# Attention stage of a transformer layer: router with a stationary gate in column strips, and per-sequence mixing as four 64x64 tiles

### What does this kernel compute?

```
x = x + attention(lora(x))                      # (64, 64, 512)
w = weights[conditions]                         # one 64x64 matrix for each sequence
xf = einsum('bct,bcd->bdt', x, w)               # mixing of the 64 tokens of a sequence
router = xf.reshape(-1, 512) @ gate_w.T         # 8 experts
gate   = sigmoid(xf @ shared_gate_w.T)          # a ninth column
... experts (top 2 of 8) and a shared expert on xf, added to x
```

### Which lines change?

The mixing is done as four matmuls of a 64x64 stationary matrix against 256 columns, one for each sequence and half of the features; they write the two PSUM banks `OB` and `XB`. The zero half of the old block-diagonal matrix is no longer there. The mixed rows are kept in another layout, so each unit's store to memory is two transfers of 1 KB pieces in place of one of 2 KB rows. In the router the gate, padded to 32 columns, is stationary, and each of the four feature chunks goes to a column strip of its own with 128 moving columns. The four partial results are copied by ScalarE to `router_parts`; a later step, `turn_router`, turns them with one transpose and adds the four parts on VectorE into the logits.

```
 B, T, D = 64, 64, 512
 N = B * T
 KD = D // P
+GP = 32
+HALF = D // 2
 H, DH = 16, 32
 ADAPTERS, RANK = 8, 16
 E, TOPK, FE = 8, 2, 352
...
         for u in range(UNITS):
             if u:
                 steps.append(("load", u))
-            steps.extend([("norm", (u, 0)), ("norm", (u, 1)), ("wo", u - 1)])
+            steps.extend([("norm", (u, 0)), ("turn_router", u - 2), ("norm", (u, 1)), ("wo", u - 1)])
             if u < UNITS - 1:
                 steps.append(("scores", u + 1))
             steps.extend([("PT", (u, 0)), ("PT", (u, 1)), ("mix", u - 1)])
...
             begin(u + 1, 1, "soft")
             steps.extend([("mixT", u - 1), ("PV", u), ("router", u - 1), ("oT", u)])
             begin(u + 1, 1, "exp")
-        steps.extend((kind, UNITS - 1) for kind in ("wo", "mix", "mixT", "router"))
+        steps.extend([("turn_router", UNITS - 2)] + [(kind, UNITS - 1) for kind in ("wo", "mix", "mixT", "router", "turn_router")])
         return steps
 
     for u in range(UNITS):
         steps.append(("load", u))
+        of("turn_router", u - 2)
         steps.append(("scores", u))
         steps.append(("soft", (u, 0)))
         steps.append(("exp", (u, 0)))
...
         w_lo = {n: sb(f"{n}_lo", [P, KD, D], F32R) for n in names}
         A_hi, A_lo = sb("A_hi", [P, KD, P], F32R), sb("A_lo", [P, KD, P], F32R)
         B_hi, B_lo = sb("B_hi", [P, D], F32R), sb("B_lo", [P, D], F32R)
-        gate = sb("gate", [P, KD, E + 1])
         raw = keep["rows"][0:2]
         x_hi, x_lo = sb("x_hi", [P, KD, BLK], F32R), sb("x_lo", [P, KD, BLK], F32R)
         h_hi, h_lo = sb("h_hi", [P, KD, BLK], F32R), sb("h_lo", [P, KD, BLK], F32R)
...
         PT = [sb(f"PT{i}", [P, KD, P]) for i in range(2)]
         o_hi, o_lo = sb("o_hi", [P, KD, P], F32R), sb("o_lo", [P, KD, P], F32R)
         x1 = [sb(f"x1_{i}", [P, D]) for i in range(2)]
-        xf = sb("xf", [P, D])
+        xf = sb("xf", [P, 2, HALF])
         xfT = sb("xfT", [P, KD, P])
-        mixw = [sb(f"mixw{i}", [P, P]) for i in range(2)]
+        mixw = [sb(f"mixw{i}", [P, T]) for i in range(2)]
+        parts = sb("router_parts", [P, P])
+        xa_hi, xa_lo = sb("xa_hi", [P, BLK], F32R), sb("xa_lo", [P, BLK], F32R)
         cos, sin = sb("cos", [P, T]), sb("sin", [P, T])
         causal = sb("causal", [P, T])
         ident = keep["ident"]
         cond = sb("cond", [1, B], I32)
-        lidx = sb("lidx", [P, B], I32)
-        lidf = sb("lidf", [P, B])
+        lidx = parts[:, 0:B].bitcast(I32)
+        lidf = parts[:, B:2 * B]
         lmask = sb("lmask", [P, B])
         owner, scal = sb("owner", [P, 1]), sb("scal", [P, 1])
         rmax, sums, rinv = sb("rmax", [P, 2, H // 2]), sb("sums", [P, 2, H // 2]), sb("rinv", [P, 2, H // 2])
         xa_f = rot[0]
-        xa_hi, xa_lo = sb("xa_hi", [P, BLK], F32R), sb("xa_lo", [P, BLK], F32R)
+        gate = sb("gate", [P, KD, GP])
 
         SB = ctx.enter_context(nc.psum_tensor("score_banks", [P, 4, 512], F32))
-        ps = [ctx.enter_context(nc.psum_tensor(f"ps{i}", [P, 512], F32)) for i in range(4)]
-        DB, OB, XB = ps[0:2], ps[2], ps[3]
+        DB = [ctx.enter_context(nc.psum_tensor(f"ps{i}", [P, 512], F32)) for i in range(2)]
+        OX = ctx.enter_context(nc.psum_tensor("ps_ox", [P, 2, 512], F32))
+        OB, XB = OX[:, 0, :], OX[:, 1, :]
 
         s_const = sem("const_loaded")
         s_lora = sem("lora_const_loaded")
...
         s_mw = [sem(f"mix_weights_loaded{i}") for i in range(2)]
         s_x1st = [sem(f"x1_stored{i}") for i in range(2)]
         s_mix, s_xfe, s_mixT, s_xfTe = sem("mix_done"), sem("xf_copied"), sem("mixT_done"), sem("xfT_copied")
-        s_turn, s_shuffle = sem("buffer_turn"), sem("shuffle_turn")
-        s_rt, s_rte = sem("router_done"), sem("logits_copied")
+        s_turn, s_shuffle, s_mixgo = sem("buffer_turn"), sem("shuffle_turn"), sem("mix_turn")
+        s_rt, s_rtp, s_rtt, s_rte = sem("router_done"), sem("router_parts_copied"), sem("router_turned"), sem("logits_copied")
         s_xfst, s_xfTst = sem("xf_stored"), sem("xfT_stored")
 
         WLOADS = [("A", a["A_T"].rearrange("(k p) m -> p k m", p=P), A_hi, A_lo),
...
                     sp.dma_start(x1[j][:], a["x"][bass.ds(g * P, P), :]).then_inc(s_xt[j], 16)
                     for m in range(2):
                         c = sp.value_load(cond[0:1, bass.ds(g * 2 + m, 1)], min_val=0, max_val=a["mix_w"].shape[0] - 1)
-                        sp.dma_start(mixw[j][m * T:(m + 1) * T, m * T:(m + 1) * T],
+                        sp.dma_start(mixw[j][m * T:(m + 1) * T, :],
                                      a["mix_w"][bass.ds(c, 1), :, :].rearrange("o c d -> (o c) d")).then_inc(s_mw[j], 16)
 
                 def wo(jj, q, u):
...
                 def mix(jj, q, u):
                     g = unit(jj, q, u)
                     sp.wait_ge(s_xfe, unit(jj, q, u, 1, 1))
-                    sp.dma_start(a["xf"][bass.ds(g * P, P), :], xf[:]).then_inc(s_xfst, 16)
+                    for h in range(2):
+                        sp.dma_start(a["xf"][bass.ds(g * P, P), h * HALF:(h + 1) * HALF].rearrange("(s t) j -> t s j", t=T),
+                                     xf[h * T:(h + 1) * T, :, :]).then_inc(s_xfst, 16)
 
                 def mixT(jj, q, u):
                     g = unit(jj, q, u)
...
                 run(sp, {"preload": preload, "xload": xload, "load": load, "wo": wo, "mix": mix, "mixT": mixT})
                 for s in s_x1st:
                     sp.wait_ge(s, 16 * (NT // 2))
-                sp.wait_ge(s_xfst, 16 * NT)
+                sp.wait_ge(s_xfst, 32 * NT)
                 sp.wait_ge(s_xfTst, 16 * NT)
 
             @block.scalar
...
                 def mix(jj, q, u):
                     act.wait_ge(s_mix, unit(jj, q, u, 1, 1))
                     positive(act, s_mixT, unit(jj, q, u))
-                    positive(act, s_xfst, unit(jj, q, u, 16))
-                    act.activation(xf[:], XB[:], ACT.Copy).then_inc(s_xfe, 1)
+                    positive(act, s_xfst, unit(jj, q, u, 32))
+                    act.activation(xf[:], OX[:, :, 0:HALF], ACT.Copy).then_inc(s_xfe, 1)
 
                 def mixT(jj, q, u):
                     act.wait_ge(s_mixT, unit(jj, q, u, 1, 1))
...
                     positive(act, s_xfTst, unit(jj, q, u, 16))
                     act.activation(xfT[:].rearrange("p c k -> p (c k)"), XB[:], ACT.Copy).then_inc(s_xfTe, 1)
 
+                def router(jj, q, u):
+                    act.wait_ge(s_rt, unit(jj, q, u, 1, 1))
+                    act.activation(parts[:], XB[:, 0:P], ACT.Copy).then_inc(s_rtp, 1)
+
                 run(act, {"weights": weights, "xsplit": xsplit, "dense": dense, "exp": exp, "PT": PTc, "oT": oT,
-                          "mix": mix, "mixT": mixT})
+                          "mix": mix, "mixT": mixT, "router": router})
 
             @block.gpsimd
             def _(pool):
                 nc.gpsimd.memset(xfT[:], 0.0).then_inc(s_zero, 1)
-                for m in mixw:
-                    nc.gpsimd.memset(m[:], 0.0).then_inc(s_zero, 1)
                 pool.wait_ge(s_wlo, max(i for i, k in enumerate(STAGE_OF) if k >= 2) + 1)
                 nc.gpsimd.memset(V[:], 0.0).then_inc(s_vzero, 1)
 
...
 
                 def mix(jj, q, u):
                     pe.wait_ge(s_x1, unit(jj, q, u, 1, 1))
-                    if isinstance(jj, int) and jj == 0 and q == 0 and u == 0:
-                        pe.wait_ge(s_zero, 3)
                     pe.wait_ge(s_mw[u % 2], unit_half(jj, q, u, 32) + 32)
-                    pe.matmul(XB[:], mixw[u % 2][:], x1[u % 2][:], start=True, stop=True).then_inc(s_mix, 1)
+                    pe.sem_inc(s_mixgo, 1)
+                    for h in range(2):
+                        for m in range(2):
+                            rows = slice(m * T, (m + 1) * T)
+                            mm = pe.matmul(OX[h * T:(h + 1) * T, m, 0:HALF], mixw[u % 2][rows, :],
+                                           x1[u % 2][rows, h * HALF:(h + 1) * HALF], start=True, stop=True)
+                    mm.then_inc(s_mix, 1)
 
                 def mixT(jj, q, u):
                     pe.wait_ge(s_xfe, unit(jj, q, u, 1, 1))
-                    for c in range(KD):
-                        mm = pe.transpose(XB[:, c * P:(c + 1) * P], xf[:, c * P:(c + 1) * P], ident[:])
+                    turned = XB.rearrange("p (h k s t) -> p h k s t", h=2, k=2, s=2)
+                    for k in range(2):
+                        for m in range(2):
+                            mm = pe.transpose(turned[:, :, k, m, :], xf[:, m, k * P:(k + 1) * P], ident[:])
                     mm.then_inc(s_mixT, 1)
 
                 def router(jj, q, u):
                     pe.wait_ge(s_xfTe, unit(jj, q, u, 1, 1))
                     for c in range(KD):
-                        mm = pe.matmul(XB[:, 0:E + 1], xfT[:, c, :], gate[:, c, :], start=(c == 0), stop=(c == KD - 1))
```

(29 more changed lines are left out.)

### What does the profiler show before the change?

The page is one execution under the profiler, slowest core; times in us unless marked ns, Lnnn a source line. Parts: engine busy times, 40 slices in busy tenths (PEclk is TensorE's granted clock), DMA queues, the critical chain, the costliest instruction groups (busy, mean ns, idle before and its releaser), DMA issues. The chain is left out here.

```text
span 2016.9 us, 34853 instructions
## 1 busy us (share of the span) xinstructions
PE 1911.5 (95%) x11900; PEld 1595.1 (79%) x11901; DVE 890.3 (44%) x1586; ACT 534.6 (27%) x899; POOL 512.6 (25%) x613
## 2 busy tenths in 40 slices
PE   7999998999999978999999999999989999999997
PEld 5777776777777756888888888888879888989996
DVE  5775767676676674652121212222132333323321
ACT  3232222322222233311111111111132333323332
POOL 2341322314040400016530000000004444444443
PEclk9999999999999998999999999999999999999999
DMA  5021111121121233211020101011035555444443
GB/s 161 27 70 60 62 55 55 54 67 61 57 65 54 70 119 116 89 63 40 25 65 1 62 0 62 0 63 65 33 132 106 117 109 116 88 102 78 77 77 58
DMA packets 70854, 140.26 MB, mean 70 GB/s; under 512 B 16258, under 2 KB 17154, under 8 KB 70626
## 3 DMA queue, kind: packets, MB, share of 16 engines
q1 hardware_dynamic: 52770, 101.47, 15.0%
q0 software_dynamic: 17984, 37.38, 10.7%
HBM read 86.05 MB, written 52.83 MB: 69 GB/s over the span
## 5 line engine op out<-in xcount | busy, mean ns | idle before, releaser
L947 PE MATMUL pt<-xb_hi,s_hi 128*128 128x512 f32 x704 | 275.2, 391 | 6.9 <-DVE s_lo L1106 6.9
L948 PE MATMUL pt<-xb_lo,s_hi 128*128 128x512 f32 x704 | 274.9, 390 | 0.0
L949 PE MATMUL pt<-xb_hi,s_lo 128*128 128x512 f32 x704 | 274.7, 390 | 0.0
L1122 DVE TENSOR_TENSOR hidden<-hidden,pt 128x512 f32<-128x512 f32 x88 | 60.5, 688 | 451.0 <-ACT hidden L893 450.9
L1335 PE MATMUL pu<-e_hi,xgT_hi 128*128 (+1 forms) x568 | 192.7, 339 | 3.1 <-DVE xgT_lo L1415 3.1
L893 ACT ACTIVATE hidden<-pt 128x512 f32<-128x512 f32 x88 | 52.6, 598 | 509.9 <-PE pt L949 509.9
L1337 PE MATMUL pu<-e_hi,xgT_lo 128*128 (+1 forms) x568 | 186.6, 329 | 0.0
L1336 PE MATMUL pu<-e_lo,xgT_hi 128*128 (+1 forms) x568 | 185.6, 327 | 0.0
L947 PEld LDWEIGHTS pt<-xb_hi,s_hi 128*128 128x128 f32 x704 | 132.8, 189 | 34.6 <-issue 7.0
L1430 DVE TENSOR_TENSOR e_hT_lo<-pu,e_hT_hi 128x384 fp32r<-128x384 f32 x71 | 39.5, 557 | 263.9 <-ACT e_hT_hi L1312 263.9
L949 PEld LDWEIGHTS pt<-xb_hi,s_lo 128*128 128x128 f32 x704 | 132.7, 188 | 27.7
(11 more groups left out here) (226 smaller groups left out, 3995.6 us busy)
## 6 DMA issues: line engine op xcount, KB each, us to landing
e_raw<-in_expert_w SPq DMA_DIRECT2D x14, 704.0 KB, 4.8
big<-in_shared_w SPq DMA_DIRECT2D x11, 768.0 KB, 4.4
x<-in_x SPq DMA_DIRECT2D x32, 256.0 KB, 3.0
x_rows<-x SPq DMA_DIRECT2D x32, 256.0 KB, 2.1
xf_rows<-xf SPq DMA_DIRECT2D x32, 256.0 KB, 2.0
xf_T<-xfT SPq DMA_DIRECT2D x32, 256.0 KB, 2.0
rows<-xf_T SPq DMA_DIRECT2D x32, 256.0 KB, 4.2
x1s<-x_rows SPq DMA_DIRECT2D x32, 256.0 KB, 5.1
```

The costliest lines, as they stand in the source:

```text
L947: pe.matmul(out, lh, rh, start=first, stop=False)
L948: pe.matmul(out, lh, rl, start=False, stop=False)
L949: return pe.matmul(out, ll, rh, start=False, stop=last)
L1122: v.tensor_tensor(hid[j][:], hid[j][:], F2[j][:], ALU.mult).then_inc(s_h, 1)
```

### What were the times without the change?

| what | before |
|---|---|
| measured time, median of 3 | 2016.89 us |
| span of the profiled execution (first to last instruction; the page has no other time for it) | 2016.9 us |
| TensorE matmul busy | 1911.5 us (95%) |
| VectorE, ScalarE, GpSimd busy | 890.3, 534.6, 512.6 us |
| mean granted TensorE clock | 0.980 of full speed |
| stretch 190 to 780 us (attention): TensorE matmul busy | 541.62 of 590.00 us |
| same stretch: VectorE busy, ScalarE busy, granted clock | 393.51 us, 170.90 us, 0.97 |
| ScalarE, PSUM copy of 128x512 (o_hi, xfT, at 409 us) | 0.60 us |
| VectorE, copy of the logits 128x9 (at 411.53 us) | 0.15 us |

### What was predicted before the run?

The prediction took TensorE to set the pace for most of the attention stage. About 14 us gained over 32 units, less some 4 us given back in the last block and final turn, gave 2007 us, range 1997 to 2017 us.

### Did it help?

The edit hardly moved the run time (+0.5%).

The kernel with the change took 2027.37 us (median of 5 runs, 2019.19 to 2035.31); the kernel before took 2018.22 us (5 runs, 2016.29 to 2019.33). The ratio is 1.005, with a 95% interval of 1.003 to 1.0069: slower, where the prediction had 2007 us.

What follows compares the result with a forecast made beforehand.

Steps and rivals of the forecast that it cites:

- The gain on TensorE: Mixing, router and added transpose on TensorE: some 0.45 us less per unit, about 14 us over 32 units.
- The doubt that small tiles might not overlap: New mixing on TensorE: 64x64 tiles might not overlap, so mixing takes 1.07 us, not the assumed 0.7 us.
- the slower case: Mixing at 1.07 us and delayed o_hi pushing VectorE back 0.3 us in 17 units: about 2023 us; slower: chance 0.08.
- this sum falls in idle time: VectorE: the sum of the router's parts, like the extra stores, falls in idle time; no cost charged.
- What the prediction named for the last block: Last block: ScalarE copies the router's parts before o_hi, with nothing to hide it, about 0.9 us in each of four units.
- time saved on TensorE shortens a unit: Mixing, transposes and router lie between the wait for VectorE and the next scores, so savings there shorten the unit either way.

### Why was the prediction wrong?

**The gain on TensorE was real, and larger than forecast.** The prediction put mixing, router and turn at 0.45 us less per unit, 14 us in all. Measured start to start they are 0.72 us shorter: the mixing as four 64x64 tiles went from 0.96 to 0.59 us, the router with a stationary gate from 0.91 to 0.36 us, and the added turn takes 0.20 us. That is 23 us over 32 units. It arrives where the clock holds: one block takes 88.66 us before (start of a mixing at 606.00 us to the same one a block later at 694.66 us) and 85.85 us after (592.94 to 678.79 us), 0.70 us less per unit. The doubt that small tiles might not overlap, on which the slower case rested, did not come true. The page TensorEngine Tiling (Array Packing) of the Trainium skill, section The Solution, gives four independent tiles for 64x64; the trace agrees as far as 0.59 us goes against 0.96 us.

**The main cause of the loss is the place of the new sum on VectorE in the last block: 13.5 to 16 us.** The prediction said that this sum falls in idle time. It doesn't: in the last block it stands in VectorE's list behind a normalisation, and the next output projection on TensorE needs the PSUM bank that the sum reads. The projection waited 15.8 us in five waits (6.81 us in the first, 2.64 us in each of the next three), and the last block took 65.0 us where it had taken 54.3 us. With the turn and its sum moved ahead of the normalisation, and nothing else, the kernel took 2011.05 us, 0.9947 of the kernel before, against 2027.37 us with the change as it was; the last block then took 51.5 us. Between two kernels timed together, whose other long waits were filled, the same move was worth 13.5 us (2001.01 to 1987.47 us). In the traces this cost is part wait and part clock: the two last blocks lie 13.5 us apart; TensorE was idle 7.5 us longer (22.6 against 15.1 us) and busy 6.0 us longer with the same matmuls (42.4 against 36.4 us), at a granted clock of 0.87 against 1.00.

**What the prediction named for the last block was too large.** It charged 0.9 us a unit for ScalarE copying the router's parts ahead of o_hi. From the router's start to the start of o_lo on VectorE it was 1.18 us before (719.50 to 720.68 us) and 1.29 us after (707.38 to 708.67 us): 0.1 us. It had looked at the queue of ScalarE, and not at that of VectorE, where the new wait arose.

**The clock was missing from the sum.** The prediction took it that time saved on TensorE shortens a unit whether or not the mixing then waits for VectorE. But a wait isn't only its own length: in each of the seven blocks ahead of the last, the mixing waits for VectorE twice for 1.7 to 2.8 us, and behind 10 of these 14 waits in the change and 7 of them in the kernel before the granted clock falls to 1.2 GHz. One such drop takes 1.7 us of full-clock time, since matmuls of 128x512 then follow every 0.42 us in place of 0.23 us. The page TensorE: Matmul & The Clock Gate of the Trainium skill, section HAM oscillation — how this bites in real kernels, tells of a kernel that starts each tile slow after a wait for a transfer. Its waits are longer than these; the trace here shows the same fall behind shorter waits, and for VectorE. Filling the two long waits of each block with matmuls that nobody reads showed the size: the change went from 2027.37 to 2001.01 us, and the kernel before from 2017.67 to 2004.54 us. In the profiled executions that took the drops ahead of the last block from 12 to 1 and from 8 to 1. So this cost was 13 us in the kernel before and 24 to 26 us in the change (24 between two kernels timed together, both with the turn moved), 10 to 13 us more. Some of this gain, 8.9 of 20.5 us between the two profiled executions of the change, fell behind the last block, where nothing was filled; why is open. The mixing alone, without the new router, met the same: 11.5 us of matmul time saved, 2.5 us of kernel time gained, with the wait for VectorE 5.3 us longer and its runs at a clock of 0.974 to 0.978.

**The sum, put right.** 23 us saved, 13.5 to 16 us lost to the place of the sum and 10 to 13 us more to the clock gives 1 to 7 us slower; measured are 9 us (2018.22 to 2027.37 us). The rest is not accounted for; the median of the kernel before alone differed by 2.5 us between two sets of runs (2017.67 and 2020.17 us), and the runs of the change by 16 us. Either loss taken away by itself put the kernel below the one before (2011.05 and 2001.01 us, against 2020.17 us). With both taken away it took 1987.47 us, 0.9837 of the kernel before.

**What stays open.** Not every long wait is followed by a drop: in the profiled executions the waits of 1.94 us at 657.42 us in the change and of 2.27 us at 425.01 us before have none, while those of 2.49 us at 416.28 us and of 2.28 us at 515.69 us have one. Length alone doesn't decide it: one of 2.32 us at 592.94 us in the change has none either. Why the change's waits meet a drop more often wasn't separated into their greater length and the smaller work around them. The new router without the new mixing wasn't run.

### What carries over to other kernels?

When a step is split in two and the second half goes onto an in-order engine, look at what stands ahead of it in that engine's list and at who needs the buffer that it reads, in the steady schedule and in the last block separately: here a sum of 0.19 us held up the twelve matmuls of a projection, and its place alone was worth 13.5 to 16 us. Where a trace shows the granted clock fall behind waits, price a wait with the slow work behind it. Where the engine must wait anyway, matmuls into a free PSUM bank that end just before the wait does can pay: 13 us here in the old kernel, 24 to 26 us in the new one.

### What did the runs show of the hardware that was not expected?

- The spread of the change's runs, 16 us, goes with the clock: span times mean granted clock is 1959.5 to 1960.8 us in all five.
- Adding 16 matmuls of 128x512 to each of seven blocks made the kernel faster by 24 to 26 us (2011.05 to 1987.47 us with the turn moved, 2027.37 to 2001.01 us without).
- The float32 router with 32 stationary columns in four strips took 0.36 us for eight records of 128 moving columns, where the 128-column stationary with only 9 moving columns took 0.91 us.
